# Two scalings of quantized weights moved from GpSimd to VectorE

## The edit

Both multiplications of a piece are done by VectorE: the one by the reciprocal scales directly ahead of the clamp, with a wait for its result, and the one by the scales directly behind the rounding. GpSimd keeps the spreading of the softmax reciprocals (L443). ScalarE's reuse of the two square buffers now waits for the finished FP4 piece of two pieces before, not for its rounding.

```diff
             spread_reciprocals(L1, 0)
             pool.wait_ge(G["wblkmax"], 2 * NMAT + 1)
             pool.partition_all_reduce(wmax[:, :], wmax_p[:, :], P, RMAX).then_inc(G["gmax"], 1)
-            for t in range(HEADS):
-                if t and t % 2 == 0:
-                    spread_reciprocals(L1, t // 2)
-                for i in QUANT[t]:
-                    over_scale(i)
-                for i in QUANT[t - 2] if t >= 2 else []:
-                    times_scale(i)
-            for i in QUANT[HEADS - 2] + QUANT[HEADS - 1]:
-                times_scale(i)
+            for g in range(1, L1.groups):
+                spread_reciprocals(L1, g)
...
                 if i >= 2:
-                    act.wait_ge(G["wgrid"], i - 1)
+                    act.wait_ge(G["wfp4"], i - 1)
...
             def clamp_weights(i):
-                m, j = divmod(i, MCOLS // SUB)
-                dve.wait_ge(G["wover"], i + 1)
-                clamp(w_raw[:, m, j * SUB:(j + 1) * SUB]).then_inc(G["wclamped"], 1)
+                w = sub(w_raw, i)
+                dve.wait_ge(G["wscale"], i // (MCOLS // SUB) + 1)
+                then(dve.tensor_tensor(blocks(w), blocks(w), sub_blocks(3, i), ALU.mult))
+                clamp(w).then_inc(G["wclamped"], 1)

             def weights_to_grid(i):
-                m, j = divmod(i, MCOLS // SUB)
-                w = w_raw[:, m, j * SUB:(j + 1) * SUB]
+                w = sub(w_raw, i)
                 dve.wait_ge(G["wsquare"], i + 1)
                 then(add_grid(w, w_square[:, i % 2, :]))
-                off_grid(w, w_square[:, i % 2, :], w).then_inc(G["wgrid"], 1)
+                then(off_grid(w, w_square[:, i % 2, :], w))
+                dve.tensor_tensor(blocks(sub(w_fp4, i)), blocks(w), sub_blocks(2, i), ALU.mult).then_inc(G["wfp4"], 1)
```

More of the change, by code:

```diff
@@ L246, in build @@
             "k1", "k1hi", "k1lo", "parthi", "ctxlo", "part", "q1", "q1hi", "q1lo", "j", "v1out",
-            "wblkmax", "gmax", "wscale", "wover", "wclamped", "wsquare", "wgrid", "wfp4",
+            "wblkmax", "gmax", "wscale", "wclamped", "wsquare", "wfp4",
             "y1", "wturned", "centred", "xq", "turn_xq", "xqT", "gu", "silu", "hid", "hscale", "hover", "clamped", "square", "hgrid", "hq0", "hq1", "turn_h", "hT0", "hT1", "down",
@@ L453, in _ @@
                 split(i)
-            def sub(v, i):
-                m, j = divmod(i, MCOLS // SUB)
-                return v[:, m, j * SUB:(j + 1) * SUB]
-            def sub_blocks(k, i):
-                m, j = divmod(i, MCOLS // SUB)
[L461 to L471, removed]
             spread_reciprocals(L1, 0)
@@ L1384, in to_grid, with sub, sub_blocks @@
                 return off_grid(a, square, a)
+            def sub(v, i):
+                m, j = divmod(i, MCOLS // SUB)
+                return v[:, m, j * SUB:(j + 1) * SUB]
+            def sub_blocks(k, i):
+                m, j = divmod(i, MCOLS // SUB)
+                return spread(wblk[:, k, m, j * (SUB // BLK):(j + 1) * (SUB // BLK)], SUB)
             def clamp_weights(i):
-                m, j = divmod(i, MCOLS // SUB)
-                dve.wait_ge(G["wover"], i + 1)
-                clamp(w_raw[:, m, j * SUB:(j + 1) * SUB]).then_inc(G["wclamped"], 1)
+                w = sub(w_raw, i)
+                dve.wait_ge(G["wscale"], i // (MCOLS // SUB) + 1)
+                then(dve.tensor_tensor(blocks(w), blocks(w), sub_blocks(3, i), ALU.mult))
+                clamp(w).then_inc(G["wclamped"], 1)
             def weights_to_grid(i):
-                m, j = divmod(i, MCOLS // SUB)
-                w = w_raw[:, m, j * SUB:(j + 1) * SUB]
+                w = sub(w_raw, i)
                 dve.wait_ge(G["wsquare"], i + 1)
                 then(add_grid(w, w_square[:, i % 2, :]))
-                off_grid(w, w_square[:, i % 2, :], w).then_inc(G["wgrid"], 1)
+                then(off_grid(w, w_square[:, i % 2, :], w))
+                dve.tensor_tensor(blocks(sub(w_fp4, i)), blocks(w), sub_blocks(2, i), ALU.mult).then_inc(G["wfp4"], 1)
             def between1(t):
```

## What the kernel has to compute

```python
def fake_quant_nvfp4(x, global_scale):
    xb = x.reshape(sh[:-1] + (sh[-1] // BLOCK, BLOCK))
    amax = jnp.max(jnp.abs(xb), axis=-1, keepdims=True)
    sc = jnp.clip(amax / FP4_MAX * global_scale, 0.0, FP8_MAX)
    sc8 = sc.astype(jnp.float8_e4m3fn).astype(jnp.float32)
    dq = sc8 / global_scale
    safe_dq = jnp.where(dq == 0.0, 1.0, dq)
    a = jnp.clip(jnp.abs(xb) / safe_dq, 0.0, FP4_MAX)
    q = jnp.sign(xb) * _FP4_VALS[jnp.digitize(a, _FP4_MIDS)]
    return (q * dq).reshape(sh)

x = x + tanh(g_xattn[0]) * xattn0(layernorm(x), ctx)
x = x + tanh(g_ffn[0])   * ffn0(layernorm(x))
x = x + tanh(g_xattn[1]) * xattn1(layernorm(x), ctx, bias)   # 16 heads of 64
s_w = fp4_global_scale(w)     # for gate, up and down: wq = fake_quant_nvfp4(w, s_w)
x = x + tanh(g_ffn[1])   * (fp4(silu(xq @ gate.T) * (xq @ up.T)) @ down.T)
```

## Where the time went without the edit

| | before |
|---|---|
| time, median of 3 runs | 209.17 us (208.27 to 222.95) |
| time of the profiled execution | 207.91 us |
| its span, slowest core (fastest) | 206.1 us (202.7) |
| PE busy | 182.3 us (88%) |
| VectorE (DVE) busy | 147.4 us (72%) |
| ScalarE (ACT) busy | 120.7 us (59%) |
| GpSimd (POOL) busy | 64.6 us (31%) |
| granted TensorE clock, slowest core | 0.967 |
| chain that ended last | PE 50%, DVE 34%, issue 6%, ACT 4%, DMA 4%, POOL 1% |

### Its profile

The page is one execution under the profiler, slowest core; times in us unless marked ns, Lnnn a source line. Parts: engine busy times, 40 slices in busy tenths (PEclk is TensorE's granted clock), DMA queues, the critical chain, the costliest instruction groups (busy, mean ns, idle before and its releaser), DMA issues.

```text
span 206.1 us, 4241 instructions; the slowest of 8 cores (202.7 to 206.1 us)
## 1 busy us (share of the span) xinstructions
PE 182.3 (88%) x1660; PEld 147.5 (72%) x1660; DVE 147.4 (72%) x311; ACT 120.7 (59%) x212; POOL 64.6 (31%) x72
## 2 busy tenths in 40 slices
PE   7398899999999996796969989999889999997963
PEld 7156786777677894774757877878669888785962
DVE  3057999798998844439639856668469899885992
ACT  5265699989742462535545654756539597266321
POOL 8038610007678000000000512723427468400220
PEclk9879999999999999669969999999999999999999
DMA  5946988799892000000000000000050000000000
GB/s 125 245 155 142 207 200 207 187 291 328 266 332 94 3 0 0 0 3 0 2 0 0 5 0 3 0 0 2 3 204 3 0 0 5 0 3 0 3 0 25
DMA packets 5251, 15.68 MB, mean 76 GB/s; under 512 B 1008, under 2 KB 2032, under 8 KB 4336
## 3 DMA queue, kind: packets, MB, share of 16 engines
q1 hardware_dynamic: 4800, 15.21, 25.8%
q10 hardware_dynamic: 432, 0.20, 0.4%
HBM read 11.09 MB, written 0.13 MB: 54 GB/s over the span
## 4 chain that ended last, share of the span: by engine, by line
PE 50%; DVE 34%; issue 6%; ACT 4%; DMA 4%; SPq 1%; POOL 1%; DVEq 0%; ACTq 0%
PE ps_j L543 10%; PE ps_j L532 7%; DVE t_probs L1117 6%; PE ps_o L655 6%; PE ps_s L608 6%; PE ps_t L549 6%; DMA t_ctxT<-ctxT_dram 4%; DVE t_wblk L1229 3%; PE ps_s L592 3%; DVE t_w_raw L1373 3%; PE ps_s L532 3%; DVE t_k_lo L1219 2%; PE ps_s L699 2%; PE ps_t L794 2%; DVE t_w_raw L1377 2%
## 5 line engine op out<-in xcount | busy, mean ns | idle before, releaser
L881 ACT ACTIVATE t_probs<-t_probs,t_negmax 128x1024 f32<-128x1024 f32 x32 | 36.9, 1154 | 11.9 <-DVE t_negmax L1117 11.7
L893 ACT ACTIVATE t_pt<-ps_t 128x512 f32<-128x512 f32 x43 | 24.0, 598 | 14.1 <-PE ps_t L549 13.9
L549 PE MATMUL ps_t<-t_ident,t_probs 128*128 128x128 f32 x216 | 30.3, 278 | 0.8 <-DVE t_pt L1137 0.8
L549 PEld LDWEIGHTS ps_t<-t_ident,t_probs 128*128 128x128 f32 x216 | 24.6, 142 | 7.5 <-issue 3.9
L1117 DVE CUSTOM_DVE_ANT_0 t_probs<-ps_s,t_fside 128x1024 f32<-128x1024 f32 x16 | 19.5, 1216 | 10.4 <-PE ps_s L608 10.4
L655 PE MATMUL ps_o<-t_pt,t_v 128*64 128x128 f32 (+1 forms) x448 | 25.0, 278 | 0.2
L543 PE MATMUL ps_j<-t_wv_hi,t_ctx_hi 128*128 128x256 f32 x60 | 18.8, 313 | 4.8 <-DVE t_k_lo L1219 4.2
L655 PEld LDWEIGHTS ps_o<-t_pt,t_v 128*64 128x64 f32 (+1 forms) x448 | 18.3, 125 | 4.7 <-issue 3.3
L443 POOL TENSOR_SCALAR t_rec_wide<-t_rec 128x128 f32<-128x128 f32 x12 | 4.1, 342 | 55.4 <-DVE t_rec L1128 38.8
L1117 DVE CUSTOM_DVE_ANT_0 t_probs<-ps_s,t_mask_bias 128x1024 f32<-128x1024 f32 x16 | 19.4, 1219 | 2.3 <-PE ps_s L592 2.2
L470 POOL TENSOR_TENSOR t_w_fp<-t_w_raw,t_wblk 128x512 bf16<-128x512 f32 x12 | 12.8, 1069 | 23.4 <-DVE t_w_raw L1377 23.4
(11 more groups left out here) (234 smaller groups left out, 404.2 us busy)
## 6 DMA issues: line engine op xcount, KB each, us to landing
t_w_raw<-w_ff_dram SPq DMA_DIRECT2D x3, 1024.0 KB, 10.4
t_k<-t_k_hi SPq DMA_DIRECT2D x16, 128.0 KB, 2.4
t_k<-t_k_lo SPq DMA_DIRECT2D x16, 128.0 KB, 2.4
t_wk<-wk_dram SPq DMA_DIRECT2D x1, 1024.0 KB, 9.3
t_wq<-wq_dram SPq DMA_DIRECT2D x1, 1024.0 KB, 9.0
t_wv<-wv_dram SPq DMA_DIRECT2D x1, 1024.0 KB, 12.0
t_wp<-wp_dram SPq DMA_DIRECT2D x1, 1024.0 KB, 4.8
t_ctxT<-ctxT_dram SPq DMA_DIRECT2D x2, 256.0 KB, 6.1
```

What stands on the lines that cost most here:

```text
L549: mm = pe.transpose(bank[:, i * P:(i + 1) * P], piece, eye)
L881: act.activation(probs[:, t % NB, :], probs[:, t % NB, :], ACT.Exp, scale=-1.0, bias=negmax[:, n, t:t + 1], accum_out=den[:, n, t:t + 1]). ...
L893: act.activation(pt[:, g % 2, t % L.side, chunks, :].rearrange("p c q -> p (c q)"), turn_bank(L, t, half)[0], ACT.Copy).then_inc(s["copyac ...
```

## Timing with the edit

The edit cost 1.6% of the run time.

The changed kernel took 212.85 us (median) against 209.70 us before: ratio 1.0155, 95% interval 1.0108 to 1.0203, so slower by about 3.2 us. Some runs are disturbed (one half of the chip at a lower clock, or the run over 1.5% above the fastest of its kernel): they are left out of every ratio, but not out of the medians, and where no ratio is given too few others were left.

A forecast was written before the change was run, and what follows sets the result against it. TensorE and VectorE share the limit, with VectorE deciding between 163 and 177 us. About 0.6 us late up to 162 us plus 2.0 us after moves the end 2.6 us, from 209.2 to 211.8 us, range 209.8 to 213.6 us.

The forecast's parts named there:

- VectorE sets the end of attention: From 163 to 177 us VectorE has no idle time until its product releases TensorE's last weighing; every added microsecond reaches the end.
- Two multiplications of 0.7 us, and 0.8 us of stretching removed: Per piece on VectorE between 163 and 177 us: 1.4 us added, 0.8 us of stretching gone, 3.1 us in place of 2.5.
- Only the steps behind 150 us count: Before 150 us VectorE idles 1.7 to 2.5 us per step, so the added multiplications hide there.
- The terms of the sum: Three steps between 150 and 162 us come about 0.6 us late; four at 164 to 174 us add 2.0 us.
- GpSimd's last multiplication leaves no gain: At the output projection: taking this multiplication off GpSimd gains nothing, since the projection waited for VectorE.
- The tail: Work from the residual addition to the final one: the forecast sum of 2.6 us has no term for it.
- a clock loss: A TensorE pause ahead of its last weighing could lower its clock and cost another microsecond or two.

## Looking back

### Why the prediction came out right, and what it missed

The main cause: behind the last subtraction of keys VectorE is the engine that the end waits for, and there a weight piece costs it 3.11 us instead of about 2.5 us. The two multiplications add 1.4 us, and the end of GpSimd's interference gives back 0.8 us. The last stretch, from VectorE's last subtraction of keys (at about 150 us) to its addition of attention's result to the residual, took 30.72 us before and 33.13 us after, on each of eight cores: 2.4 us of the 3.2 us measured (209.70 to 212.85 us, ratio 1.0155).

- **VectorE sets the end of attention: right.** The prediction held that TensorE's last weighing is released by VectorE's product. After the change TensorE pauses 1.72 and 0.82 us for VectorE there; before it did not. With both multiplications left out altogether the stretch was only 0.3 us shorter than before (30.42 us), with VectorE waiting for TensorE. So the kernel before stood where the two engines were level, and any net time added to VectorE came straight out at the end.
- **Two multiplications of 0.7 us, and 0.8 us of stretching removed: right in size.** They took 0.67 and 0.69 us, and the passes fell from up to 1.54 to 0.69 us. The prediction laid the stretching on GpSimd's multiplications without telling them apart (and put all 24 at about 1.1 us, where the first ones took 1.29 us on average; they are off the path). In most steps it is the first multiplication, by the reciprocal scales, that falls beside the passes. With only this one moved to VectorE, the second ran beside VectorE's maximum (1.22 us, as ever), and the last stretch took 31.0 us, 0.3 us more than before; the kernel took 209.68 us against 209.57, medians without an interval. The second does the same where it meets the passes: the 1.54 us pass at 174 us that the prediction read was stretched by a second multiplication, and with only the first moved a clamp still took 1.17 us in place of 0.43 and a pass 1.24 us in place of 0.69 in the last pieces. With only the second moved, passes beside GpSimd still took 1.43 us, the last stretch 32.6 us on four cores and 33.9 us on the four where TensorE's clock fell, and the kernel was 1.53% slower (0.71% to 2.34%).
- **Only the steps behind 150 us count: right.** Ahead of 150 us both kernels take the same time (28.9 us for the last six subtractions of keys). With just the first five pieces on VectorE the last stretch stayed at 30.7 us; with just the last seven it was 33.0 us. The terms of the sum, 0.6 us up to 162 us and 2.0 us after, came out as 0.5 and 1.9 us. The idle time ahead of 150 us does not hide everything that could be added there: with just the first five pieces moved, one step had both the added work and GpSimd's multiplications, took 4.7 us and came out 0.37 us late.
- **GpSimd's last multiplication leaves no gain: right.** The last part of the output projection starts 0.05 us behind the end of VectorE's last product, before the change and after.
- **The tail: missed.** The sum held nothing for the tail, the work from the residual addition to the final one, and the prediction gave 211.8 us where 212.85 us was measured, inside its range. Of that difference 0.5 us is the time before, 209.70 us over all runs and not 209.17; the rise was 3.15 us where 2.6 us was forecast. On the slowest core of each profile the tail was 0.67 us longer after the change, since TensorE's last eight matmuls got a granted clock of 0.50 and took 1.87 us instead of 1.03 us. The prediction did name a clock loss as a risk, but behind the pause ahead of the last weighing, where the clock stayed at 1.00. With the change and 30 more clock-keeping matmuls (work of no use, which fills the pause) the last eight took 1.03 us on all cores and the kernel was 0.76% slower than before (0.32% to 1.19%), or 1.6 us. The 2.4 us of the stretch, less the 0.2 us by which the tail is then shorter, are 2.2 us and within the interval.

What stays open: why that clock falls on some cores. The pause was 2.2 us before and 2.0 us after, and the last eight matmuls took longer than 1.03 us on four of eight cores before and on all eight in some degree after. The other profiles point to the change and not to chance: where GpSimd still made the second multiplications of the last pieces (the kernel before, the one with only the first moved, the one with only the first five pieces moved) it was 6 of 24 cores, and where it did not (the change, only the second moved, both left out, only the last seven pieces moved) 30 of 32. The cores of one execution are not independent, and no run shows what links the two. So 2.4 us are shown to be the change's; the further 0.8 us are in part this clock, and lie within the interval of the ratio (2.3 to 4.3 us).

The interference agrees with the Trainium skill, "SBUF — State Buffer", section "Who interferes with whom": a VectorE instruction with two SBUF inputs contends with a GpSimd instruction that reads SBUF, and one with at most one SBUF input, outside the two-port modes, does not. In this case's traces the two-input rounding passes went from 0.69 to 1.43 us beside a multiplication on GpSimd, while the maximum, which has one input in PSUM and one in SBUF, kept 1.21 to 1.22 us. The clamp, with one SBUF input, was not spared (1.17 us for 0.43), and no run here shows which mode it ran in.

### What to carry to other kernels

Price a move to VectorE by what it adds less what its neighbour on GpSimd was costing it, and look at each GpSimd instruction by itself: the one that lies beside two-input passes is worth moving, the one that lies beside work with an operand in PSUM, here the maximum, is free where it is. Count the result only in the steps where VectorE has less idle time than the move adds. Where two engines are level, as here, even a perfect removal wins next to nothing (0.3 us), while every addition shows in full.

### What the hardware showed that was not expected

- GpSimd and VectorE lengthen each other: two multiplications on GpSimd that take 1.06 us each alone took 2.95 us together beside VectorE's two-input passes, and the passes beside them took 1.43 us each where they take 0.69 us alone. That was with only the second multiplication on VectorE: nothing then held GpSimd back between two pieces, it ran both in one go, and VectorE's steps alternated between 3.95 and 2.4 us.
- TensorE's clock fell after a pause of 1.8 us on one core and not on another with the same program: with the second multiplication alone on VectorE, four cores fell to a granted clock of 0.5 (1.2 GHz) for 3.7 us and lost 1.3 us, and four stayed at 1.00.
- Filling TensorE's pause of 2.0 us shortly ahead of the last eight matmuls down to 0.33 us, with 30 more matmuls of no use, took the tail from 23.44 to 22.62 us on the slowest core.
